# Expert loop of four tiles per pass, with TensorE reading a tile's table entries once

## The chip, the cores and the metric

The kernel runs on one core of one Trainium2 chip. The metric is the device time of one execution in microseconds. TensorE is written PE in the rows, its weight loads PEld, VectorE DVE, ScalarE ACT, GpSimd POOL and SyncE SP; a q behind a name (PEldq) marks what the sequencer of that engine does by itself: loads from a table into a register, register arithmetic, branches, waits.

## The reference, cut to what matters

A transformer block: layer norm, linear attention, layer norm, then a mixture of experts on 4096 tokens of 256 channels. The change touches only the experts.

```python
scores = sigmoid(xf @ gate_w + bias)                 # 8 experts
top_scores, top_idx = top_k(scores, 2)               # two experts for each token
up   = einsum('th,ehi->tei', xf, up_w) + up_b        # 256 -> 1024
hact = gelu(up)
eo   = einsum('tei,eih->teh', hact, down_w) + down_b # 1024 -> 256
combined = einsum('teh,te->th', eo * 0.1, w)         # w: zero but for the two experts
...
out = out / (max(abs(out), -1) + 1e-06)
```

## The kernel before, in words

Ahead of the experts (up to about 480 us) the kernel does attention, the router and the shared expert, and scatters every token's row into a region of its expert. The expert stage walks over tiles of 256 rows (`TR`), each of one expert. There are at most `ET` = 39 tiles, of which the first `FULL` = 32 always exist; tiles 32 to 38 are done only where the tables say so (`needed`, `unneeded`). In the profiled execution 34 tiles were done.

Which expert a tile has is known only at run time. Small tables in SBUF hold it: `stab[j]` is the slot (0 or 1) of the two weight buffers in which tile j's expert lies, 2 for a tile that is not needed, `ktab[j]` the running number of that expert, against which the weights' semaphore `w_ok` is compared. `entry` (L941, its load at L942) reads one table entry into a register, with a check of its bounds.

All engines walk over the tiles by the same helper `tiles` (L1657): tiles 0 to 3 are written out, a hardware loop `Fori` (L1661) does two tiles at a pass for tiles 4 to 29, tiles 30 and 31 are written out, and so is the conditional tail.

On TensorE, `body(j)` does the up products of the *next* tile, `up(j + 1)`, then `down(j)`. Each starts with two `entry` calls, `slot` and `k_exp`. [...] `up` is 48 products of 256 columns into `psUp` (L1758). `down` first transposes the rows of tile j + 2 (`turn_h`, 4 products into `psH`, L1736) and then does 48 products into `psE` (L1780). Each product has its own weight load. So a tile is U (48), H (4), E (48) on TensorE, in that order; in code each stands twice.

The other engines: ScalarE does gelu and the rounding of the hidden values (`gu` L1819, `gTh` L1824) and scales the result (`ys` L1838); VectorE does the remainders (`gTl` L1883, `eT` L1878), takes the result from PSUM (`yc` L1903), sums and normalises; GpSimd scatters and gathers rows by indirect DMA (L2001, L2010, L2020); SyncE loads the rows of tiles to come and the weights of the next expert. They use `tiles` too, and so have their own loop of two tiles.

An earlier stage (attention's second half, router, shared expert) is also a hardware loop on TensorE, VectorE, ScalarE and GpSimd, `staggered` (L996), with two passes.

In the compiled program the loop of the experts has, for one pass of two tiles, 888 instructions on TensorE (of which 400 matmuls and 400 weight loads, half of them skipped in an execution), 203 on VectorE, 214 on ScalarE, 64 on SyncE and 44 on GpSimd. The `staggered` loop has 889 on TensorE, 344 on VectorE, 107 on ScalarE and 48 on GpSimd.

Of the kernel before, what the change touches and what calls it, by code (L numbers as in the profile page):

```python
# [31 lines left out]
E, TOPK = 8, 2  # L32
# [6 lines left out]
FULL = N * TOPK // TR  # L39
# [26 lines left out]
def adaln_block(nc, x, Wq, bq, Wk, bk, Wv, bv, Wo, bo, ln_g, ln_b, gate_w, gate_b, up_w, up_b,  # L66
# [64 lines left out]
    ktab = keep("ktab", [P, ETL], I32)  # L131
    stab = keep("stab", [P, ETL], I32)
# [109 lines left out]
    with ExitStack() as mem, nc.Block() as block:  # L242
# [279 lines left out]
        def _(pe):  # L522
# [149 lines left out]
            def norms(g, tiles):  # L672
                pe.wait_ge(sq_ok, g + 1)
                for t in tiles:
                    for k in range(CK):
                        at = g * NQ + t * HEADS + k * (P // D)
                        mm = nc.tensor.matmul(psT[:, 1, at:at + P // D], square_of(g)[:, k, t * P:(t + 1) * P], heads[:],
                                              start=True, stop=True)
                if tiles[-1] == TG - 1:
                    mm.then_inc(nm_mm, 1)  # L680
# [260 lines left out]
    def entry(eng, table, j, most):  # L941
        return eng.value_load(table[0:1, bass.ds(j, 1)], min_val=0, max_val=most)  # L942
# [711 lines left out]
    o_st = [sem(f"o_st{i}") for i in range(2)]  # L1654
    MC = MK // 2

    def tiles(eng, body, last=None):  # L1657

        for j in range(4):
            body(j, j % 2, True, j // 2)  # L1660
        with eng.Fori(2, FULL // 2 - 1) as i:  # L1661
            body(2 * i, 0, True, i)
            body(2 * i + 1, 1, True, i)
        body(FULL - 2, 0, True, FULL // 2 - 1)
        body(FULL - 1, 1, True, FULL // 2 - 1)
        with ExitStack() as nest:
            for j in range(FULL, ET):
                if last is not None:
                    with unneeded(eng, j):
                        last(j)  # L1670
                nest.enter_context(needed(eng, j))
                body(j, j % 2, j + 1 < ET, j // 2)
            if last is not None:
                last(ET)

    def needed(eng, j):

        return eng.If_ne(eng.to_reg(entry(eng, stab, j, 2)), 2)

    def unneeded(eng, j):  # L1680

        return eng.If_eq(eng.to_reg(entry(eng, stab, j, 2)), 2)

    assert ET % 2 == 1
    with ExitStack() as mem, nc.Block() as block:
# [5 lines left out]
        def _(sp):  # L1691
# [32 lines left out]
            sp.dma_start(dbias[:], down_b.partition_broadcast(P)).then_inc(db_in, 16)  # L1724
            ahead(0)
            tiles(sp, body)

        @block.tensor
        def _(pe):
            def turn_h(j, u, i):  # L1730
                pe.wait_ge(h_in[u], 16 * i + 16)
                if later(j, 1):
                    pe.wait_ge(ht_lo, j)
                for k in range(CK):
                    for h in range(2):
                        mm = nc.tensor.transpose(psH[:, k * TR + h * P:k * TR + (h + 1) * P],  # L1736
                                                 hin[:, u, h, k * P:(k + 1) * P], ident[:])
                mm.then_inc(ht_mm, 1)

            def up(j, u):  # L1740
                slot = entry(pe, stab, j, 2)
                k_exp = entry(pe, ktab, j, E)

                def free(m):
                    if later(j, 1):
                        pe.wait_ge(eu_g, MK * j - MK + m + 1)

                for s in range(2):
                    with pe.If_eq(pe.to_reg(slot), s):
                        pe.wait_ge(w_ok, 2 * k_exp + 1)  # L1750
                        pe.wait_ge(ht_lo, j + 1)
                        for c in range(MC):
                            free(2 * c + 1)
                            for m in (2 * c, 2 * c + 1):
                                n = 0
                                for k in range(CK):
                                    for a, b in PASSES:
                                        mm = nc.tensor.matmul(psU[:, c, (m % 2) * TR:(m % 2 + 1) * TR],  # L1758
                                                              wup[s][:, a, k, m * P:(m + 1) * P], eT[:, u, b, k],
                                                              start=(n == 0), stop=(n == 5))  # L1760
                                        n += 1
                            mm.then_inc(eu_mm, 1)

            def down(j, u, more, i):

                slot = entry(pe, stab, j, 2)
                k_exp = entry(pe, ktab, j, E)
                for s in range(2):
                    with pe.If_eq(pe.to_reg(slot), s):
                        if more:  # L1770
                            turn_h(j + 2, u, i + 1)
                        pe.wait_ge(w_ok, 2 * k_exp + 2)
                        if later(j, 2):
                            pe.wait_ge(ey_ev, j - 1)
                        pe.wait_ge(eu_lo, MC * j + MC)
                        for h in range(2):
                            n = 0
                            for m in range(MK):
                                for a, b in PASSES:
                                    mm = nc.tensor.matmul(psE[:, u, h * C:(h + 1) * C],  # L1780
                                                          (gTh, gTl)[a][:, u, m, h * P:(h + 1) * P], wdn[s][:, b, m],
                                                          start=(n == 0), stop=(n == 3 * MK - 1))
                                    n += 1
                        mm.then_inc(ey_mm, 1)

            turn_h(0, 0, 0)
            up(0, 0)
            turn_h(1, 1, 0)

            def body(j, u, more, i):  # L1790
                if more:
                    up(j + 1, 1 - u)
                down(j, u, more, i)

            tiles(pe, body)

        @block.scalar
        def _(act):
# [262 lines left out]
```

## Time and profile before

| | us |
|---|---|
| median of 3 runs | 934.91 (934.0 to 935.88) |
| profiled execution | 932.59 |
| its span, first to last instruction | 930.8 |
| PE busy in the span | 854.2 (92%) |
| PEld busy | 786.6 (85%) |
| DVE busy | 632.7 (68%) |
| ACT busy | 476.2 (51%) |
| mean granted TensorE clock | 0.961 |

Busy time of an engine counts its data instructions alone: what a sequencer does by itself is not in it. The ends of matmuls are modelled, so a busy PE is not a PE at its peak; starts are measured. "issue" as what ended a wait means that the engine waited for nothing that the profile shows but its own sequencer.

### The profile page before, as it was taken

Reading aid. Unit: us, or ns where it says so; the run is one execution under the profiler, and the core shown is the slowest. Engines: PE = TensorE matmul, PEld = TensorE weight load, DVE = VectorE, ACT = ScalarE, POOL = GpSimd, SP = SyncE. Lnnn points to the kernel's source line nnn. Section 1 sums busy time; section 2 is a strip of 40 time slices with the busy share of each in tenths; the row PEclk is TensorE's granted clock in tenths of the full one; section 3 lists DMA queues with packets and bytes.
Section 4 is the critical chain, followed back from the end, with each engine's and each line's share of the span. In section 5 each row is a group of like instructions: output and inputs, shape, how many; then the busy total and the mean of one; then the engine's idle time right before and its main releaser. Section 6 shows DMA issues by size and latency. Waiting matters only on the chain. (4 is left out here: it accounts for less than half of the span.)

```text
span 930.8 us, 21414 instructions
## 1 busy us (share of the span) xinstructions
PE 854.2 (92%) x5989; PEld 786.6 (85%) x5990; DVE 632.7 (68%) x1671; ACT 476.2 (51%) x880; POOL 409.4 (44%) x415
## 2 busy tenths in 40 slices
PE   6899999799999999999959999999999999999981
PEld 5688788788888888888849999998999999999980
DVE  4778777456887777788755666657667666666652
ACT  3765555315434435535526565555555555555530
POOL 3723500210531523432520566654666666555564
PEclk9999999759999999999979999999999999999996
DMA  8120000350421412421583333343434343344442
GB/s 286 68 91 1 1 0 1 90 136 1 116 49 70 117 37 81 116 47 71 175 278 128 95 96 93 92 146 74 92 89 93 91 91 85 76 81 84 95 84 43
DMA packets 68608, 82.78 MB, mean 89 GB/s; under 512 B 23217, under 2 KB 56970, under 8 KB 68400
## 3 DMA queue, kind: packets, MB, share of 16 engines
q0 software_dynamic: 25792, 39.39, 18.3%
q1 hardware_dynamic: 40576, 40.28, 13.8%
q10 hardware_dynamic: 2160, 2.15, 0.7%
q8 instruction: 37, 0.61, 0.3%
q14 instruction: 43, 0.35, 0.1%
HBM read 45.44 MB, written 41.55 MB: 93 GB/s over the span
## 5 line engine op out<-in xcount | busy, mean ns | idle before, releaser
L1758 PE MATMUL psUp<-eT,wup 128*128 128x256 f32 x1632 | 206.0, 286 | 10.4 <-issue 6.7
L1758 PEld LDWEIGHTS psUp<-eT,wup 128*128 128x128 f32 x1632 | 199.6, 193 | 15.9 <-issue 15.4
L1780 PE MATMUL psE<-wdn,gTh 128*128 128x256 f32 x1088 | 196.3, 283 | 0.0
L1780 PEld LDWEIGHTS psE<-wdn,gTh 128*128 128x128 f32 x1088 | 167.2, 190 | 0.0
L1780 PE MATMUL psE<-wdn,gTl 128*128 128x256 f32 x544 | 152.5, 280 | 0.0
L2020 POOL DMA_INDIRECT out<-fin,oidx x68 | 109.4, 1609 | 23.5 <-issue 15.5
L1819 ACT ACTIVATE gu<-psUp,ubias 128x256 f32<-128x256 f32 x272 | 113.3, 468 | 9.6 <-PE psUp L1758 4.6
L1838 ACT ACTIVATE ys<-yc,meta 128x256 f32<-128x256 f32 x68 | 30.9, 502 | 163.8 <-DVE yc L1903 163.8
L1883 DVE TENSOR_TENSOR gTl<-gu,gTh 128x512 fp32r<-128x512 f32 x136 | 93.7, 689 | 28.9 <-ACT gTh L1824 27.5
L2001 POOL DMA_INDIRECT gx<-shared_part,meta x68 | 70.2, 1032 | 86.4 <-DMA shared_part<-ys,widx 68.6
L2010 POOL DMA_INDIRECT shared_part<-ys,widx x68 | 71.1, 1046 | 78.7 <-ACT ys L1838 43.8
L1780 PEld LDWEIGHTS psE<-wdn,gTl 128*128 128x128 f32 x544 | 103.5, 190 | 0.0
L1199 ACT ACTIVATE gf<-psU,sbu 128x512 f32<-128x512 f32 x64 | 44.1, 690 | 113.5 <-PE psU L1114 113.4
L1114 PE MATMUL psU<-h2T,su 128*128 128x512 f32 x384 | 100.9, 400 | 0.9 <-ACT gf L1199 0.9
L1126 PE MATMUL psY<-sd,ghi 128*128 128x256 f32 x512 | 96.8, 288 | 2.6 <-DVE glo L1329 2.6
L1567 POOL DMA_INDIRECT expert_in<-h,post x64 | 65.5, 1023 | 55.1 <-DVEq L1396 38.0
L1126 PEld LDWEIGHTS psY<-sd,ghi 128*128 128x128 f32 x512 | 82.1, 191 | 7.5 <-DVE glo L1329 4.4
L1824 ACT CAST gTh<-gu 128x512 fp32r<-128x512 f32 x136 | 84.5, 621 | 4.4
L1114 PEld LDWEIGHTS psU<-h2T,su 128*128 128x128 f32 x384 | 69.5, 190 | 15.0 <-ACT gf L1199 1.4
L1126 PE MATMUL psY<-sd,glo 128*128 128x256 f32 x256 | 72.8, 284 | 0.0
L1903 DVE TENSOR_TENSOR yc<-psE,dbias 128x512 f32<-128x512 f32 x34 | 23.5, 692 | 71.6 <-PE psE L1780 42.4
L604 PE MATMUL psG<-xn,kn 128*128 128x257 f32 x256 | 61.0, 383 | 6.1 <-DVE kn L768 6.0
(283 smaller groups left out, 1404.5 us busy)
## 6 DMA issues: line engine op xcount, KB each, us to landing
hin<-expert_in SPq DMA_DIRECT2D x36, 256.0 KB
X<-in_L_attn_x SPq DMA_DIRECT2D x8, 512.0 KB, 7.4
X<-bo_row POOLq DMA_DIRECT2D x8, 512.0 KB, 5.6
shared_part<-prow SPq DMA_DIRECT2D x8, 512.0 KB, 8.3
out<-X SPq DMA_DIRECT2D x8, 512.0 KB, 4.0
shared_part<-sh SPq DMA_DIRECT2D x7, 512.0 KB, 3.1
raw_up<-in_L_ffn_up_w SPq DMA_DIRECT2D x3, 1024.0 KB, 8.1
raw_dn<-in_L_ffn_down_w SPq DMA_DIRECT2D x3, 1024.0 KB
```

What stands on the lines that cost most here:

```text
L604: mm = nc.tensor.matmul(psG[:, j, 0:C + 1], kn[:, t, j * P:(j + 1) * P], xn[:, f % XR, t], start=(f == 0 and t == 0), stop=(f == NG - 1 an ...
L1114: mm = nc.tensor.matmul(psU[:, m % 2], su[:, b, k, m * P:(m + 1) * P], h2T[:, r, a, k], start=(n == 0), stop=(n == 5))
L1126: mm = nc.tensor.matmul(psY[:, t // 2, (t % 2) * C:(t % 2 + 1) * C], lhs, sd[:, b, m], start=(m == 0 and t % 2 == 0 and n == 0), stop=(m = ...
L1567: nc.gpsimd.indirect_dma_start(out=hs[:, :], out_offset=bass.IndirectOffsetOnAxis(ap=post[:, r, t, k:k + 1], axis=0), in_=h2[:, r, t], in_ ...
L1758: mm = nc.tensor.matmul(psU[:, c, (m % 2) * TR:(m % 2 + 1) * TR], wup[s][:, a, k, m * P:(m + 1) * P], eT[:, u, b, k], start=(n == 0), stop ...
L1780: mm = nc.tensor.matmul(psE[:, u, h * C:(h + 1) * C], (gTh, gTl)[a][:, u, m, h * P:(h + 1) * P], wdn[s][:, b, m], start=(n == 0), stop=(n ...
L1819: nc.scalar.activation(gu[:, c % 2, m], psU[:, c, m * TR:(m + 1) * TR], ACT.Gelu, bias=ubias[:, bass.ds(e * MK + 2 * c + m, 1)]).then_inc( ...
L1824: nc.scalar.copy(gTh[:, u, 2 * c:2 * c + 2], gu[:, c % 2]).then_inc(eu_hi, 1)
L1883: nc.vector.tensor_tensor(gTl[:, u, 2 * c:2 * c + 2], gu[:, c % 2], f32(gTh[:, u, 2 * c:2 * c + 2]), ALU.subtract).then_inc(eu_lo, 1)
L2001: nc.gpsimd.indirect_dma_start(out=gx[:, u, h], out_offset=None, in_=sx[:, :], in_offset=token).then_inc(g_in[u], 16)
L2010: nc.gpsimd.indirect_dma_start(out=sx_half[:, :], out_offset=first, in_=ys[:, u, h], in_offset=None, bounds_check=2 * N - 1, oob_is_err=Fa ...
L2020: nc.gpsimd.indirect_dma_start(out=out[0], out_offset=token, in_=fin[:, u, h], in_offset=None, bounds_check=N - 1, oob_is_err=False, compu ...
```

## The change

`tiles` does four tiles at a pass in place of two: tiles 4 to 27 in six passes, tiles 28 to 31 written out. It takes a new argument `enter`, called ahead of tile 0, at the start of every pass, and ahead of tile 28; only TensorE gives one. On TensorE the table entries are read by `weights_of(j)` and kept in `held`: `enter(j)` reads those of tiles j and j + 1 (four loads), and every body reads those of tile j + 2 (two loads) between `up(j + 1)` and `down(j)`. `up` and `down` are handed their entries and read none. No semaphore wait and no arithmetic of the data engines changes.

```diff
-    def tiles(eng, body, last=None):
+    def tiles(eng, body, last=None, enter=None):
+        if enter is not None:
+            enter(0)
         for j in range(4):
             body(j, j % 2, True, j // 2)
-        with eng.Fori(2, FULL // 2 - 1) as i:
-            body(2 * i, 0, True, i)
-            body(2 * i + 1, 1, True, i)
-        body(FULL - 2, 0, True, FULL // 2 - 1)
-        body(FULL - 1, 1, True, FULL // 2 - 1)
+        with eng.Fori(1, FULL // 4 - 1) as i:
+            if enter is not None:
+                enter(4 * i)
+            for c in range(4):
+                body(4 * i + c, c % 2, True, 2 * i + c // 2)
+        if enter is not None:
+            enter(FULL - 4)
+        for j in range(FULL - 4, FULL):
+            body(j, j % 2, True, j // 2)
...
-            def up(j, u):
-                slot = entry(pe, stab, j, 2)
-                k_exp = entry(pe, ktab, j, E)
-
+            def weights_of(j):
+                return entry(pe, stab, j, 2), entry(pe, ktab, j, E)
+
+            def up(j, u, slot, k_exp):
...
-            def down(j, u, more, i):
-
-                slot = entry(pe, stab, j, 2)
-                k_exp = entry(pe, ktab, j, E)
+            def down(j, u, more, i, slot, k_exp):
...
-            up(0, 0)
+            up(0, 0, *weights_of(0))
             turn_h(1, 1, 0)
+            held = {}
+
+            def enter(j):
+                held["now"], held["next"] = weights_of(j), weights_of(j + 1)
 
             def body(j, u, more, i):
                 if more:
-                    up(j + 1, 1 - u)
-                down(j, u, more, i)
-
-            tiles(pe, body)
+                    up(j + 1, 1 - u, *held["next"])
+                    follow = weights_of(j + 2)
+                down(j, u, more, i, *held["now"])
+                if more:
+                    held["now"], held["next"] = held["next"], follow
+
+            tiles(pe, body, enter=enter)
```

## Rows read from the trace of the kernel before

**Rows 1.** Page: the chain that ended last, share of the span by line.
```profile
PE psUp L1758 19%; PE psE L1780 18%; PE psH L1736 2%; DMA gx<-shared_part,meta 1%; ACT gu L1819 1%; DVEq L942 1%; DMA shared_part<-ys,widx 1%; DVE yc L1903 0%; ACT gTh L1824 0%; POOL out L2020 0%; DVE gTl L1883 0%; ACT ys L1838 0%; DVE bs L1910 0%; DVE eT L1878 0%; DVE top L1921 0%
```

**Rows 2.** Chain in order of time (start, us, what): written-out tiles, slot 0.
```profile
493.24 1.45 issue
494.69 5.99 PE psUp L1758 x48
...
506.87 5.75 PE psUp L1758 x48
512.62 0.44 PE psH L1736 x4
513.06 5.75 PE psE L1780 x48
```

**Rows 3.** Same view: the up products of one pass of the loop.
```profile
567.78 0.30 issue
568.08 6.01 PE psUp L1758 x48
...
580.34 5.98 PE psUp L1758 x48
```

**Rows 4.** PEldq by line, 589 to 594 us: min/median/max ns, first and last start.
```profile
L1769 PEldq COMPARE_BRANCH  x1: 207/207/207, 590.2 to 590.2; - x1
...
L1661 PEldq COMPARE_BRANCH  x1: 208/208/208, 590.6 to 590.6; - x1
...
L942 PEldq TENSOR_LOAD <-stab x1: 303/303/303, 591.0 to 591.0; - x1
...
L1749 PEldq COMPARE_BRANCH  x1: 75/75/75, 592.4 to 592.4; - x1
```

**Rows 5.** TensorE's timeline: two long waits (start, us, what, idle before and releaser).
```profile
631.71 7.45 PE L1758 MATMUL psUp<-eT,wup 128*128 128x256 f32 x48 [1.87 <-DVE eT L1878]
...
903.63 0.63 PE L1736 MATMUL psH<-ident,hin 128*128 128x128 f32 x4 [2.70 <-issue]
```

**Rows 6.** Loads from the table ktab by TensorE's sequencer, whole span.
```profile
L942 PEldq TENSOR_LOAD <-ktab x69: 296/302/626, 483.4 to 902.8; - x69
```

**Rows 7.** Line L996, the loop of the earlier stage: branch back, first instruction of a pass.
```profile
L996 ACTq FUSED_REGOPS  x2: 59/62/65, 271.6 to 342.8; - x2
L996 PEldq FUSED_REGOPS  x2: 55/55/55, 272.2 to 343.5; - x2
...
L996 DVEq FUSED_REGOPS  x2: 92/95/98, 278.6 to 347.3; - x2
...
L996 ACTq COMPARE_BRANCH  x2: 40/47/54, 342.6 to 409.9; - x2
...
L996 PEldq COMPARE_BRANCH  x2: 83/158/232, 343.2 to 410.4; - x2
...
L996 DVEq COMPARE_BRANCH  x2: 59/66/72, 344.4 to 411.6; - x2
```

**Rows 8.** DMA queues, 344.4 to 348 us: instruction fetches (packets, MB, share).
```profile
q14 instruction: 3, 0.02, 2.2%
```

**Rows 9.** DMA queues, 507 to 566 us: the large instruction queue.
```profile
q8 instruction: 8, 0.13, 1.0%
```

**Rows 10.** DMA queues, 566 to 862 us: the only line of instruction fetches.
```profile
q14 instruction: 1, 0.01, 0.0%
```

**Rows 11.** DMA queues, 862.5 to 869.5 us, after the loop of the experts.
```profile
q8 instruction: 1, 0.02, 0.9%
```

**Rows 12.** Page: instruction queues, whole span.
```profile
q8 instruction: 37, 0.61, 0.3%
q14 instruction: 43, 0.35, 0.1%
```

**Rows 13.** Waits of VectorE and ScalarE, 483 to 931 us (us in total, times, longest).
```profile
DVE yc L1903 <- PE psE L1780: 42.4, 18, 2.6
...
ACT ys L1838 <- DVE yc L1903: 163.8, 34, 6.0
```

## The prediction

> **What bounds the kernel now.** I read the chain of waits first. In the expert stage it consists of TensorE's two kinds of products, and no other engine holds 2% of the span [rows 1]. So only what TensorE does not compute there can be gained. I then laid the chain of a written-out tile beside that of the loop. A written-out tile is seamless: 5.75 + 0.44 + 5.75 = 11.94 us [rows 2]. In the loop the up products that begin a pass come 0.30 us late and take 6.01 instead of 5.75 us: 0.56 us lost. Those of a pass's second tile take 5.98: 0.23 us lost [rows 3]. Between up, transposes and down next to nothing is lost. So the stall has one place, from down(j) to up(j + 1), and is 0.56 + 0.23 us in two tiles.
>
> The rows of TensorE's sequencer say why. It leaves the code of down at 590.2 us [rows 4], while by the chain those products run until 592.5: it is some 2.1 to 2.3 us ahead of the array, and that lead is all the cover that branches and loads have. What it does then: branch out of down (590.2), loop branch (590.6), two loads (from 591.0 on), branch into up (592.4), then the waits of up. From the first load to the branch behind both is 592.4 - 591.0 = 1.39 us with the exact starts (a load takes 0.30, its bounds checks as long again). In all some 2.6 us against a lead of 2.1: 0.5 late. In a pass's second tile the loop branch is missing, some 2.2 us, and it is just late.
>
> **What the change removes.** Inside a pass nothing is left between down(j) and up(j + 1) but the two branches and waits: 2.2 - 1.4 = 0.8 us against a lead of 2.1, no stall. A pass of four tiles has three such places, which cost 0.23 + 0.56 + 0.23 = 1.02 us before. One of the six passes gives nothing: its up products stand at the long wait at 631.71 [rows 5], which ends with VectorE's eT, a chain that starts earlier; whatever TensorE saves within that pass it waits longer. 5 x 1.02 = 5.1, and 0.2 for tiles 29 to 31: minus 5.3 us.
>
> **What it moves.** The two loads between up(j + 1) and down(j) stay two loads, of another tile. The lead there is as before, and covers them as before: 0. If it did not, 0.1 us a tile.
>
> **What it adds at a pass's start.** enter makes four loads, where the pass began with two. They stand behind the loop branch, at the place that was already 0.5 us late, so nothing covers them: 1.39 us at each of six passes, 8.3 us. At tile 28 stand four loads instead of two and no branch back: 1.0. At tile 0 they lie ahead of tile 1's up products, which come 1.45 us late anyway [rows 2], their sequencer waiting for a semaphore: 0, and 1.3 if that wait were not there. Sum of loads and stalls: 8.3 + 1.0 - 5.3 = plus 4.0 us. The count of the loads from ktab goes from 69 [rows 6] = 1 + 2 x 34 to 1 + 34 + 8 x 2 = 51, but those that are left stand where they are not covered.
>
> **What a loop of twice the length costs.** The 888 instructions of the loop become about 1,750 on TensorE: twice the code, less four loads with their checks in each two tiles, plus enter. Where does the code come from? Queue q8 moves packets of 0.61 MB / 37 = 16 KB, q14 of 8 KB [rows 12]. While TensorE goes through new code q8 fetches 8 packets in 59 us [rows 9], that is in 4.9 tiles of some 442 instructions: about 256 instructions a packet. From the loop's first pass to its last, 566 to 862 us, it fetches none [rows 10]: TensorE's 888 instructions, 3.5 packets, stay resident. And after the loop the next fetch comes only some 6.5 us on [rows 11], so that code behind the loop was resident too: the memory also holds what was fetched ahead.
>
> The trace has one loop that is not resident: VectorE's 344 instructions in the earlier stage, 2.7 packets of q14. Its branch back stands at 344.4 us, the next instruction at 347.3, 2.9 us on, where ScalarE (107 instructions) needs 0.2 and TensorE (889) 0.3 [rows 7], and three packets are fetched in that gap [rows 8]. So a loop of 2.7 packets did not fit in VectorE's memory together with what is fetched ahead. TensorE's is larger (3.5 packets fit), but it now has to hold 6.9 and what is fetched ahead. Twice the longest length seen to fit stands nearer to the row that missed than to the one that held; I take it that it does not fit: then the branch back finds the loop's first packet gone, at five branches.
>
> The Trainium skill, Runtime: NRT & Kernel Launch, section Instruction fetch mechanics, gives TensorE 128 KiB and most engines 32 KiB, refilled in blocks of 16 KiB, and says that a taken branch out of what is held stalls for a fetch. The packets of q8 agree with the block; no run here shows the size. By it 6.9 of 8 blocks would be loop, and one for what follows. The Trainium skill, Advanced Engine Details and Errata, section ISA Cache, says "Only 2 cache lines!" of 16 KB; by that the loop of before, 3.5 packets, would be fetched anew in each pass, and rows 10 show that it is not. The measurement decides.
>
> The price of a miss: VectorE's 2.9 us less a normal 0.3 is 2.6. TensorE's packets take longer: by share of the span 0.3% x 16 x 931 / 37 = 1.2 us each, against 0.1% and 43, 0.35 [rows 12]. With one packet waited for, 2.6 + 0.85 = 3.4; with two, 4.3. Bounds 2.6 and 4.5; I take 3.4. The lead is already used up by the loads, so all of it is idle time: 5 x 3.4 = 17.0 us.
>
> Idle time of some 5 us in one piece may also cost clock. After the wait of 1.87 us the up products took 7.45 us [rows 5] instead of 6.0 [rows 3]; after that of 2.70 us the four transposes took their usual time [rows 5], and after 1.45 us up took 5.99 [rows 2]. One of three: 0 to 1.5 us a pass, I take 0.5, 2.5 us in all.
>
> The loops of VectorE and ScalarE double too, to about 406 and 428 instructions, more than the 344 that missed. Their 2.6 us stand at the start of a body, where VectorE waits for down anyway (42.4 / 18 = 2.4 us each) and ScalarE 163.8 / 34 = 4.8 us [rows 13], and TensorE is late at the same place: 0. Without that cover up to 0.5 us a pass. SyncE (128) and GpSimd (88) stay below the 107 that were resident or close to them: 0.
>
> **Sum**, against the profiled execution's 932.59: + 4.0 + 17.0 + 2.5 = 956.1. The median before stands 2.3 above that execution, so 958.4 for a median; I say 958.
>
> **The rivals.** (A) The above: TensorE's loop is not resident, 958, with its own range 948 (miss 2.6, clock kept, 4.0 + 13) to 969 (miss 4.5, clock lost each time, 4.0 + 22.5 + 7.5). (B) The loop is resident. For it speaks that TensorE held 3.5 packets and more, and that no row shows its limit; then only + 4.0 remains: 939. The 128 KiB of the Trainium skill, Runtime: NRT & Kernel Launch, section Instruction fetch mechanics, taken for the loop alone, would say this; no run here shows them. (C) Faster: resident, and a pass's start is covered. It decides at the price of an entry: with seven entries (six passes and tile 28) against 5.3 us saved, it wins below 0.76 us each, where the sum above has 9.3 / 7 = 1.3. For it: four loads in a row might overlap, and the wait of 1.87 us with its lost 1.5 us of clock might go. Against it: the loads in rows 4 follow each other with their checks, 0.7 us each. If half is hidden, 5.3 - 4.7 = 0.6 us are gained, if all is, 5.3: 932 for a median.
>
> **How the numbers follow.** A 0.81, B 0.12, C 0.07. A measurement here tells about 0.2% (1.9 us) from no change. A and most of B are slower: 0.89; of B's edge and C's 0.05 is within it, 0.06 faster. The range takes in A's own range and B: 938 to 969.
>
> **What would show it.** Right: fetches on q8 between 566 and 862 us, two or more for each pass; five idle stretches of TensorE of about 5 us (3.4 + 1.9) ahead of psUp, at every fourth tile, and none over 0.1 us at the three between; 51 loads from ktab. Wrong: no fetch on q8 in the loop (then B, with five stalls of about 1.9 us); stalls inside a pass; an expert stage set by VectorE or ScalarE instead of TensorE.

## The result, and the profile after

The changed kernel takes 979.34 us (median of 9 runs, 974.95 to 981.62) against 934.96 for the kernel before (10 runs, 932.06 to 938.37): 1.0465 times as long, 95% interval 1.0441 to 1.0489. The direction was forecast, the size was not: 44 us in place of 23, outside the range of 938 to 969.

The page of the changed kernel (977.32 us, span 975.5): busy time, the chain by line, the instruction queues.

```profile
PE 858.2 (88%) x5989; PEld 790.9 (81%) x5990; DVE 631.2 (65%) x1671; ACT 478.3 (49%) x880; POOL 411.2 (42%) x415
...
q8 instruction: 88, 1.44, 0.6%
q14 instruction: 102, 0.83, 0.3%
...
PE psUp L1764 19%; PE psE L1783 17%; PE psH L1742 2%; DMA gx<-shared_part,meta 1%; DMA shared_part<-ys,widx 1%; ACT gu L1829 1%; DVEq L942 1%; DVE yc L1913 0%; ACT gTh L1834 0%; DVE gTl L1893 0%; POOL out L2030 0%; ACT ys L1848 0%; DVE bs L1920 0%; DVE eT L1888 0%; DVE top L1931 0%
```

TensorE is still the chain [rows 1], and computes what it did. What is new is the fetching of instructions: 88 packets on q8 where there were 37, 102 on q14 where there were 43 [rows 12]; some of the increase is the longer program itself. Inside the loop, 590 to 885 us, where q8 fetched nothing before [rows 10], it now has:

```profile
q8 instruction: 45, 0.74, 1.0%
```

The time stands in five places. TensorE's timeline, the first up products after each of the five branches back (start, us, what, idle before):

```profile
599.93 7.83 PE L1764 MATMUL psUp<-eT,wup 128*128 128x256 f32 x48 [8.09 <-issue]
...
663.70 8.27 PE L1764 MATMUL psUp<-eT,wup 128*128 128x256 f32 x48 [8.44 <-issue]
...
719.92 7.54 PE L1764 MATMUL psUp<-eT,wup 128*128 128x256 f32 x48 [6.77 <-issue]
...
775.38 8.70 PE L1764 MATMUL psUp<-eT,wup 128*128 128x256 f32 x48 [7.01 <-issue]
...
833.84 8.53 PE L1764 MATMUL psUp<-eT,wup 128*128 128x256 f32 x48 [7.92 <-issue]
```

Together 38.2 us idle, and 40.9 us for products that took 6.0 a tile before [rows 3], 30: another 11 us. In the stretch of the first of them the granted clock was 0.73, a part of it at 1.2 in place of 2.4 GHz, behind 8 us without a product. Stretch, its length, busy time by engine, granted clock, DMA:

```profile
599.90:607.60 7.70, 7.67 (x48) 7.63 (x48) 2.52 (x6) 3.81 (x9) 2.45 (x3) 0.73 0.37 100
```

TensorE's sequencer at that place, 589 to 600 us, the lines that answer to [rows 4]; behind them the branch back over all six passes (min/median/max ns; the 76 is the last, which leaves the loop), and the fetches on q8 from 589.9 to 599.5 us:

```profile
L942 PEldq TENSOR_LOAD <-stab x2: 307/307/307, 594.9 to 598.1; - x2
L942 PEldq ALU_OP  x2: 32/34/36, 595.6 to 598.8; - x2
L942 PEldq TENSOR_LOAD <-ktab x2: 302/306/311, 595.7 to 598.9; - x2
...
L1663 PEldq COMPARE_BRANCH  x1: 4783/4783/4783, 589.9 to 589.9; - x1
```

```profile
L1663 PEldq COMPARE_BRANCH  x6: 76/4072/4822, 589.9 to 882.9; - x6
```

```profile
q8 instruction: 2, 0.03, 1.8%
```

The branch back alone took 4.78 us instead of 0.21. Of the four loads behind it the third starts 2.4 us after the second (595.7 to 598.1), where the fourth starts 0.8 us after the third: a second wait of some 1.7 us, behind the loop's seventh instruction. So the two waits come one behind the other, and two packets are fetched in that time. All five branches back have both: the branch takes 3.4 to 4.8 us, 4.0 more than usual on average, and the second wait is 1.5 to 2.1 us, 1.7 on average, each time behind the seventh instruction.

### The profile page after: what moved, and what is told of

Read it like the earlier page. It is cut to its first block, busy times and chain, and to the rows that moved or that the text cites. A ratio compares the mean times of both kernels' runs of the same rounds, so it can differ in the third digit from the quotient of the medians.

```text
span 975.5 us, 21047 instructions
## 1 busy us (share of the span) xinstructions
PE 858.2 (88%) x5989; PEld 790.9 (81%) x5990; DVE 631.2 (65%) x1671; ACT 478.3 (49%) x880; POOL 411.2 (42%) x415
## 4 chain that ended last, share of the span: by engine, by line
PE 38%; issue 6%; DMA 2%; DVE 2%; ACT 1%; DVEq 1%; POOL 0%; ACTq 0%; POOLq 0%
PE psUp L1764 19%; PE psE L1783 17%; PE psH L1742 2%; DMA gx<-shared_part,meta 1%; DMA shared_part<-ys,widx 1%; ACT gu L1829 1%; DVEq L942 1%; DVE yc L1913 0%; ACT gTh L1834 0%; DVE gTl L1893 0%; POOL out L2030 0%; ACT ys L1848 0%; DVE bs L1920 0%; DVE eT L1888 0%; DVE top L1931 0%
## 5 line engine op out<-in xcount | busy, mean ns | idle before, releaser
L1764 PE MATMUL psUp<-eT,wup 128*128 128x256 f32 x1632 | 214.1, 294 | 48.2 <-issue 42.6
L1764 PEld LDWEIGHTS psUp<-eT,wup 128*128 128x128 f32 x1632 | 209.8, 203 | 50.5 <-issue 50.5
```

## The experiments

The experiments were run in three groups, each beside the kernel before: at 934.30 us the loop of four alone, the loads alone, the other engines alone and the first run with kept entries; at 933.29 VectorE alone, the block's start, slot 200 and the hint; at 933.42 the change by itself and the other two runs with kept entries. "Change" below is the changed kernel.

**The loop of four tiles alone.**

```diff
-        with eng.Fori(2, FULL // 2 - 1) as i:
-            body(2 * i, 0, True, i)
-            body(2 * i + 1, 1, True, i)
-        body(FULL - 2, 0, True, FULL // 2 - 1)
-        body(FULL - 1, 1, True, FULL // 2 - 1)
+        with eng.Fori(1, FULL // 4 - 1) as i:
+            for c in range(4):
+                body(4 * i + c, c % 2, True, 2 * i + c // 2)
+        for j in range(FULL - 4, FULL):
+            body(j, j % 2, True, j // 2)
```

> The loop of four tiles alone: every engine does four at a pass, TensorE reads its entries as before, two ahead of up and two ahead of down. Theory 1 (TensorE's code is fetched anew at the branch back): the five branches back cost 4 to 5 us each, and 2 us more in up products at the lower clock, 960 to 972 us, with some 50 more fetches on q8 than before. Theory 2 (the four loads of enter, or the loads put between up and down, are the cost): 933 to 937, no idle time over 1 us at a pass's start.

Measured: 941.78 us, ratio 1.0079 (1.0052 to 1.0106). TensorE's line of the loop (min/median/max ns) and the page's q8:

```profile
L1661 PEldq COMPARE_BRANCH  x6: 76/208/219, 594.7 to 853.7; - x6
```

```profile
q8 instruction: 43, 0.70, 0.3%
```

Neither theory. A loop of 1,756 TensorE instructions, some longer than that of the change (1,746), is resident: no branch back is over 0.22 us, and of the 43 fetches none lies between 592 and 845 us. (By this count, without the unconditional branches, which no trace shows running, the loop of before has 880.) The length of TensorE's loop is not what made the 44 us.

**The loads alone, two tiles at a pass.**

```diff
-        with eng.Fori(1, FULL // 4 - 1) as i:
+        with eng.Fori(2, FULL // 2 - 1) as i:
             if enter is not None:
-                enter(4 * i)
-            for c in range(4):
-                body(4 * i + c, c % 2, True, 2 * i + c // 2)
+                enter(2 * i)
+            for c in range(2):
+                body(2 * i + c, c, True, i)
...
```

> The loads alone: the entries are read as in the change (four at a pass's start, two between up and down), but a pass has two tiles. Theory 1: TensorE's 890 instructions stay resident, 37 or 38 fetches on q8; thirteen passes pay 1.4 us for two more loads and gain 0.2 us at their second tile, 13 x 1.2 = 15 us: 945 to 953. Theory 2: a pass's start costs the 8 us of idle time that it shows in the changed kernel, twice as often: above 1000.

Measured: 962.02 us, ratio 1.0296 (1.0237 to 1.0354); the page has 37 fetches on q8. Who TensorE waited for (us, times, longest), and two stretches of up products:

```profile
PE psUp L1764 <- issue: 26.2, 14, 2.2
```

```profile
570.36:578.00 7.64, 7.64 (x51) 7.62 (x52) 4.18 (x10) 4.53 (x11) 3.42 (x5) 0.78 0.25 71
597.93:604.00 6.07, 6.07 (x50) 6.02 (x51) 3.09 (x9) 4.50 (x11) 2.32 (x3) 1.00 0.26 70
```

Theory 2 is out: a pass's start costs some 2 us, not 8. But the 945 to 953 of theory 1 was too little as well. The 14 stalls are 1.9 us each on average, as the sum of the loads has it; behind eight of them the up products of the tile took 7.5 instead of 6.0 us, at a granted clock of 0.78 (first stretch: a part of it at 1.2 in place of 2.4 GHz), behind six they did not (second). A stall of 1.9 us costs 1.9 or 3.4. Eight times 1.5 is 12 us, which the expectation lacked.

**The other engines alone: TensorE two tiles at a pass, all others four.**

```diff
+        if eng is nc.tensor:
+            with eng.Fori(2, FULL // 2 - 1) as i:
+                body(2 * i, 0, True, i)
+                body(2 * i + 1, 1, True, i)
...
+        else:
+            with eng.Fori(1, FULL // 4 - 1) as i:
+                for c in range(4):
+                    body(4 * i + c, c % 2, True, 2 * i + c // 2)
```

> TensorE as before with two tiles at a pass; VectorE, ScalarE, GpSimd and SyncE do four. Theory 1: VectorE's and ScalarE's branches back take about 3 us more, in time in which both wait for TensorE: 934 to 938, no more than 0.5 us a pass. Theory 3 (the refetch of VectorE or ScalarE makes TensorE late): 5 x 3 us or more, 950 to 979.

Measured: 942.47 us, ratio 1.0077 (1.0044 to 1.011), between the theories. It is all that the loop of four cost above. TensorE's waits of this run, and the same line of the kernel before:

```profile
PE psUp L1765 <- DVE eT L1885: 8.6, 5, 3.0
```

```profile
PE psUp L1758 <- DVE eT L1878: 3.4, 2, 1.9
```

TensorE waits 5 us longer for VectorE, and behind two of these waits its up products take 8.5 and 7.5 us where they took 7.5 and 5.9 before: 2.6 more.

**VectorE alone with four tiles.** The edit is the one above with `if eng is not nc.vector:`.

> Only VectorE does four tiles at a pass, all other engines two, as before. The loops of the four other engines together cost 8 us. If VectorE's refetch (386 instructions) makes it: 940 to 944, with TensorE's waits for eT or VectorE's late gTl longer at a pass's start. If ScalarE's does: 933 to 936.

Measured: 944.10 us, ratio 1.0124 (1.0083 to 1.0166): all of it, within the intervals, is VectorE's loop; q14 fetches 71 packets in place of 43. VectorE's lines of the loop (branch back; first instruction of the next pass, 589 to 594 us), its timeline, and two of TensorE's waits:

```profile
L1668 DVEq COMPARE_BRANCH  x6: 50/56/56, 589.7 to 847.3; - x6
```

```profile
L1668 DVEq FUSED_REGOPS  x1: 81/81/81, 593.0 to 593.0; - x1
```

```profile
594.86 0.69 DVE L1910 TENSOR_TENSOR yc<-psE,dbias 128x512 f32<-128x512 f32 x1 [5.30 <-issue]
```

```profile
632.96 1.21 PE L1765 MATMUL psUp<-eT,wup 128*128 128x256 f32 x8 [3.02 <-DVE eT L1885]
...
661.68 1.57 PE L1765 MATMUL psUp<-eT,wup 128*128 128x256 f32 x9 [3.66 <-DVE eT L1885]
```

After the branch back at 589.7 us the next instruction of VectorE's sequencer comes at 593.0, 3.3 us on (2.9 to 3.9 at the five branches back, where the loop of two tiles has 0.25), and VectorE's next data instruction, behind that pass's loads, at 594.86. TensorE feels it about a tile later: the five are followed by waits for eT of none, 3.7, 0.3, 0.9 and 1.6 us. The wait of 3.0 us at 633 stands where the kernel before waits 1.9 [rows 5].

**The change, with TensorE's loop at the start of a fetch block.** The loop of four alone was longer and resident, which leaves the place where a loop lies. A taken branch on TensorE takes 0.21 to 0.24 us, and over 0.31 where it first enters a new packet; with the count of the program this places the packets' bounds. In the loop of four alone bounds 256 instructions apart fit all 29 branches at their first taking, and 255 or 257 do not. There the loop begins four to seven instructions behind a bound and touches seven packets. The change takes 12 instructions out of the code ahead of the loop, so that its loop begins five to eight instructions ahead of that bound and touches eight; the second wait, behind the loop's seventh instruction, stands where this bound would lie.

```diff
-        with eng.Fori(1, FULL // 4 - 1) as i:
+        with eng.bass.Fori(1, FULL // 4 - 1, engines=[eng.engine], head_slot={eng.engine: 0} if enter is not None else None) as i:
```

> The change as it is, with the first instruction of TensorE's loop placed on the first of the 256 instruction slots of a fetch block (in the changed kernel it lies by count some 18 slots ahead of a block's end, so that 1746 instructions touch eight blocks; placed so they touch seven). Position theory: seven blocks stay resident, 43 to 45 fetches on q8 in place of 88, no branch back over 0.3 us; left are the stalls of the four loads, 1.9 us at seven places with the clock lost at some, and the 8 us of the other engines' loops: 946 to 960 us. Length theory (the prediction's: 6.9 packets and what is fetched ahead do not fit wherever they lie): 975 to 982, 88 fetches.

Measured: 943.65 us, ratio 1.0095 (1.006 to 1.013): 35.7 us less than the change, with the same instructions.

```profile
L1663 PEldq COMPARE_BRANCH  x7: 76/209/281, 540.6 to 849.8; - x7
```

```profile
q8 instruction: 43, 0.70, 0.3%
```

```profile
PE psUp L1764 <- issue: 12.7, 7, 2.0
...
PE psUp L1764 <- DVE eT L1888: 7.3, 4, 3.3
```

The 18 slots of the expectation are seven by the trace; eight packets are touched either way. The fetches are gone, and what is left on "issue" are the seven stalls of the four loads, 1.8 us each on average. The time lies below the 946 to 960 expected: of the other engines' 8 us little is left here, as the run at 941.25 us below shows.

**The loop of four alone, moved to slot 200 of a block.** The same argument turned round: a resident loop, made to touch eight packets. The diff is against the loop of four alone.

```diff
-        with eng.Fori(1, FULL // 4 - 1) as i:
+        with eng.bass.Fori(1, FULL // 4 - 1, engines=[eng.engine], head_slot={eng.engine: 200} if eng is nc.tensor else None) as i:
```

> The loop of four tiles with entries read as before (which took 942 us with seven blocks touched and 43 fetches), with TensorE's first instruction placed at slot 200 of a block, so that the same 1756 instructions touch eight. Position theory: some 50 fetches more, branches back of 2 to 5 us at five places and the lower clock behind them, 965 to 985. Length theory, and the theory that the four loads of enter are needed for the loss: 939 to 945 as before.

Measured: 966.03 us, ratio 1.0356 (1.0316 to 1.0395), 24 us above the same loop at its old place.

```profile
L1661 PEldq COMPARE_BRANCH  x7: 76/3921/4089, 540.3 to 870.9; - x7
```

```profile
q8 instruction: 89, 1.46, 0.7%
```

Position alone turns the refetch on. A head near the end of a block does not do it by itself: the loads alone, above, begin behind the same code as the change, touch five packets, and fetch none. The refetch costs 24 us here and 36 in the change, and the trace shows a part of the difference. A tile's products stand in the code once for each weight slot, and a branch skips the copy that is not wanted. Here the first bound lies 56 instructions behind the head, inside the first copy. At two of the five branches back this copy runs, and there is no second wait. At the other three the branch that skips it leads over the bound, and waits 2.0 to 2.6 us. The slot branches behind the second branch back, 649 to 658 us:

```profile
L1749 PEldq COMPARE_BRANCH  x2: 68/1340/2611, 654.7 to 657.4; - x2
```

In the change the bound comes seven instructions behind the head and all five wait. Also, in the executions profiled, TensorE's waits for eT fall from 12.0 us to 4.4 as the refetch comes in here, and from 7.3 to 4.1 between the change at a block's start and the change: its standing still hides more of VectorE's loop. How the 12 us divide between these is not shown.

**The change with a hint for the branch back.**

```diff
-        with eng.Fori(1, FULL // 4 - 1) as i:
+        with eng.bass.Fori(1, FULL // 4 - 1, engines=[eng.engine], hint_back_edge=enter is not None) as i:
```

Measured: 948.89 us, ratio 1.0162 (1.0116 to 1.0207).

```profile
L1663 PEldq BRANCH_PREFETCH_HINT  x6: 31/31/55, 540.6 to 801.4; - x6
...
L1663 PEldq COMPARE_BRANCH  x6: 85/223/227, 592.6 to 853.0; - x6
```

```profile
q8 instruction: 43, 0.70, 0.3%
```

The hint does more than expected: by the count the loop still touches eight packets, but none is fetched anew, and the time lies just below the 950 to 970 expected. It is 5 us above the block's start; the intervals overlap, and no run says whether the hint itself costs that.

**What the change costs by itself: TensorE as in it, at a block's start, the others with two tiles.** The edit is the one of `head_slot` 0 on TensorE, and the old loop for the others.

> TensorE as in the change with four tiles at a pass and the loop's first instruction on the first slot of a block; all other engines with two at a pass. This leaves the change's own terms: the prediction's sum without misses, plus 4.0 us and the clock lost at some of seven stalls of 1.9 us (0 to 1.5 each). 936 to 943, some 8 us below the run that had four tiles on all engines only if VectorE's refetch and these stalls do not lie on each other.

Measured: 941.25 us, ratio 1.0106 (1.0061 to 1.0151). Seven stalls, as before:

```profile
PE psUp L1771 <- issue: 12.8, 7, 2.0
```

Behind three of the seven the up products took 7.4 to 7.5 us at a granted clock of 0.77, 1.5 more than behind the other four.

**Entries kept in registers from pass to pass,** first with two tiles on all engines:

```diff
         if enter is not None:
+            enter("keep")
+        with eng.Fori(2, FULL // 2 - 1) as i:
+            if enter is not None:
+                enter("take")
+            for c in range(2):
+                body(2 * i + c, c, True, i)
+            if enter is not None:
+                enter("keep")
...
+            kept = [pe.alloc_register(f"kept{n}") for n in range(4)]
...
+                if j == "keep":
+                    for reg, value in zip(kept, held["now"] + held["next"]):
+                        pe.reg_mov(reg, value)
+                elif j == "take":
+                    a, b, c, d = [pe.snap(reg, min_val=0, max_val=(2, E)[n % 2]) for n, reg in enumerate(kept)]
+                    held["now"], held["next"] = (a, b), (c, d)
...
```

> Two tiles at a pass, entries of the next tile read between up and down as in the change, but kept in four registers from one pass to the next in place of the four loads at its start. Theory 1: resident, and nothing over the lead of 2.1 us is left between down and up; 13 x 0.8 us less what the wait at the change of experts takes back: 924 to 929 us. Theory 2 (the loads between up and down are not covered): 935 or more, idle time ahead of psH or psE.

Measured: 926.26 us, ratio 0.9911 (0.9873 to 0.9948). TensorE's waits ahead of psUp in the expert stage are only these:

```profile
PE psUp L1768 <- DVE eT L1901: 4.6, 2, 3.1
...
PE psUp L1768 <- ACT gu L1842: 1.4, 1, 1.4
```

Not one is left on "issue", where the kernel before had 16 with 6.7 us in all and slower first products behind them [rows 3]. The same kernel again, with more executions:

> The carried loop of two tiles again, with more rounds: 924 to 929 us, 0.6 to 1.2% below the kernel before.

Measured: 927.43 us, ratio 0.9926 (0.9907 to 0.9945). And with four tiles at a pass on TensorE, at a block's start, two on the others:

> As the run before it, with the entries kept in registers from pass to pass in place of the four loads. If the length of TensorE's loop is free once it is resident: the same as the carried loop of two tiles, 924 to 929. If four at a pass still cost something by themselves: above 930.

Measured: 925.14 us, ratio 0.9927 (0.9906 to 0.9948), the same. Four tiles neither cost nor bring anything on a resident TensorE. Both versions beat the kernel before by 0.7 to 0.9% and the change by 5%.

## Why the prediction was wrong, point by point

**What bounds the kernel, and the stall between down and up: right.** With the loads taken out of that place, and none put at a pass's start, no wait on "issue" is left ahead of psUp, and the kernel is 6 to 8 us faster (926.26, 927.43 and 925.14).

**The loads at a pass's start: the mechanism right, the sum too small.** The stall was forecast as 1.9 us at six passes and 1.0 more than before at tile 28; measured 1.8 to 2.0 at the six and 1.2 at tile 28, 12.8 in all. The count of loads from ktab is 51. With the others' loops undisturbed they made the kernel 7.8 us slower (941.25 against 933.42; interval 5.7 to 14.1), where + 4.0 was the sum; what it lacks is the clock, 1.5 us behind each of three stalls, an estimate of 4.5.

**The step that failed: the price of a branch back that finds its code gone, "I take 3.4", and its clock, 0.5.** Between the change and the same code at a block's start lie 35.7 us, 7.1 a branch back, where the sum had 3.9. The idle time ahead of psUp is 38.2 us in five places, against 1.9 each in the run at a block's start: 28.6 us, 5.7 each for 3.4. The rest is clock: 7.5 to 8.7 us for up products that took 6.0, about 1.6 each more than the resident run pays, for 0.5. The price was taken from VectorE's one miss, with one larger packet waited for; TensorE waited for two in turn, the branch 4.0 us longer than usual on average and the loads behind it 1.7, which makes the 5.7. The upper bound of 4.5 came from two packets fetched without a pause between; it did not hold. (A slip beside it: by its own terms rival A's low end is 934.9 + 4.0 + 13 = 952, not 948. The range did not rest on it.)

**The reason given for the miss was wrong.** It was right that the loop is fetched anew at five branches back. "6.9 and what is fetched ahead" do not fail to fit: 1,756 instructions stayed resident on seven packets. In these runs what decides is how many packets the loop touches, seven or eight, and so where it begins. The prediction counted the loop's length and not its place, and rival B (resident, 939) was one dozen instructions away: the change at a block's start took 943.65. So that A came true, and not B, was luck of the place. That the change is slower was not: the loads alone see to it.

The Trainium skill, Runtime: NRT & Kernel Launch, section Instruction fetch mechanics, gives TensorE 128 KiB in blocks of 16 KiB, which is eight. The runs fit that size: seven blocks stayed, eight did not, unless the branch was hinted, and nine packets were fetched a pass. That the eighth place goes to a packet fetched ahead is argued from these counts and not shown.

**VectorE's doubled loop, priced at 0, and 0.5 us a pass without cover: wrong.** Alone it costs 8 to 11 us. The miss itself was priced too low by up to 1 us: 2.9 to 3.9 us from the branch to the next instruction, where 2.9 was taken. The cover was counted as a mean, 2.4 us a body; TensorE waits for eT behind four of the five misses, up to 3.7 us. Why so unevenly is not shown. With the four loads in place, and TensorE late at the same passes, less of it is left: 943.65 against 941.25, 2.4 us, which the intervals do not tell from none. In the change itself TensorE waits 4.1 us for eT against 3.4 before.

**The sum with what the runs gave:** 934.96 + 7.8 (loads, with their clock) + 2.4 (other loops) + 35.7 (refetch, with its clock) = 980.9, measured 979.34. The terms are differences of one run to the next, so the sum has to close; it shares out the loss and tests nothing.

**What the profile was to show:** fetches on q8 in the loop, 51 loads from ktab, five long stalls at every fourth tile: all there. The stalls are 6.8 to 8.4 us in place of 5. Two stalls stand inside a pass, where none over 0.1 us was to be: one of 2.6 us for VectorE's eT at 641.72, where the kernel before waits 1.9 [rows 5], and one of 1.4 us, a wait for ScalarE's gu that the carried version has too.

## What to carry to other kernels

Before a hardware loop is made longer, count the fetch blocks that it touches on every engine, from the place where it begins, and look in the trace for instruction fetches inside it: a dozen instructions added or taken away ahead of a loop near the limit can cost more than any edit inside it. A hint for the branch back, or a fixed place for the loop's head, took that away here. Loads that are to be hidden must lie where the sequencer is ahead; values that outlive a pass are kept in registers, not read again at the loop's top, where the branch has used up the lead.

## What the runs showed of the hardware

TensorE kept a loop on seven packets of 16 KB without a fetch and fetched one that touched eight anew at each pass: 88 packets against 43 for the same program at a block's start, nine for each of five branches back, one more than the loop touches. The branch back then took 3.4 to 4.8 us, and 0.21 us otherwise; the first step over the next bound waited another 1.5 to 2.6 us where it was reached some 1.5 us behind the branch. With the hint, 0.22 us, and no fetch. VectorE alone with four tiles (386 instructions) took 2.9 to 3.9 us from each branch back to its next instruction, and 0.25 with two.

With the loads alone, idle time of 1.2 to 2.2 us ahead of the up products was followed by a stretch at a granted clock of 0.78, a part of it at 1.2 in place of 2.4 GHz, and by products 1.5 us slower in sum, at eight of fourteen places; at the six others the clock stayed at 1.00. What decides between them no run shows.
